# Attention denominators spread by DMA, with GpSimd adding the probability tiles and applying the reciprocals

## The chip, the cores and the metric

The kernel runs on one core of one Trainium2 chip. The metric is the device time of one execution in microseconds (us). All data are float32 in DRAM at the start and the end; many products take operands rounded to fp32r.

## What is computed

For 16 sequences of 512 tokens by 256 channels: a layer norm, then latent attention of 16 heads of 64 (with a rotary turn of queries and keys), and a mixture of 8 experts whose tokens are dealt out by a balanced assignment. Their sum with the input is the output. The part that the change touches:

```python
q = _apply_rope_subspace(q, DR)
k = _apply_rope_subspace(k, DR)
scores = jnp.einsum('bhqd,bhkd->bhqk', q, k) * scale
attn = jax.nn.softmax(scores, axis=-1)
out = jnp.einsum('bhqk,bhkd->bhqd', attn, v)
out = out.transpose(0, 2, 1, 3).reshape(b, s, H * DH)
out = out @ w_out.T + residual
...
x = x + attention(xn) + experts(xn)
```

## The kernel before, in words

Three stages run one after the other. `layer_norm_stage` takes four sequences at a time: VectorE computes the statistics (L119, L125), GpSimd the rows of scales (L178 to L194), VectorE the normed tile (L147), and ScalarE a second half, the "base" rows `x * scale + bias` that hold the input and the residual (L204). SyncE loads the next four sequences once both halves of a sequence are ready (L90 to L98) and then stores both halves to `rows_scratch` (L103). The stage also gives the router's scores.

`attention_stage` is written engine by engine, with semaphores; the order of work on each engine is the order of its `body`. A body is one sequence: four value tiles, then eight pairs of heads `p`, then the output products. Within pair `g = 8 b + p` the work is pipelined over three pairs: scores, exponentials and value products of pair `g`, the row maxima of pair `g + 1`, and projection and rotation of pair `g + 2`.

- TensorE: `maxima` (L546, four quarter steps j = 0 to 3), `project` (L485 to L487, for k and q), `scores` (L564, L565), `times_v` (L575), `denominators` (L587), `den_merged` (L594), and `out_pair` (L615). Before step j it waits until VectorE has reduced step j - 1 (`m_read`).
- VectorE: `reduce` (L933, takes the maxima from PSUM), `rotate` (L940), `k_rest` (L924) and `q_rest` (L929), which subtract the rounded half from the operand, and the softmax denominators: a 32x32 block transpose of the sums (L948, `den_rows`), the reciprocal (L952), a second transpose that spreads it (L954), and the product with the attention output (L961, `normalise`). Between them stand the router's steps, one link of a bisection in each of 14 of every 16 pairs: `route_take` (L835 to L837) at a pair's end and `route_ask` (L825 to L828) at the next one's start. The last two sequences have none.
- GpSimd: `q_rest` (L1043), `sum_k` (L1056) and `sum_q` (L1050), the rotated operands, each from two SBUF tiles; in two pairs of a sequence also the rest of a 128x1024 tile (L1038).
- ScalarE: the exponentials (L737), the rounding of q and k (L727, L730), and the copy of the transposed maxima (L718).
- SyncE issues the DMAs: `cross` (L417, L418) swaps neighbouring partitions of the rotated tile, `stack` (L431, L432) lays operands on top of one another, `spread_maxima` (L438).

The denominators come from a product with ones, into four groups of 32 partitions (head and half), two key tiles accumulated in each:

```python
for half in range(TQ // 2):
    for head in range(2):
        for j in range(2):
            r = 32 * (2 * head + j)
            last = T.matmul(xb[r:r + 32], t["ones"][:, 0:32], probs[:, p % 2, 2 * half + j, head],
```

A ring of two PSUM tiles carries the scores to ScalarE; `xb` is one PSUM bank shared by projections, denominators and router sums, in the fixed order of `x_order`.

`ffn_stage` then runs the experts. The change does not touch it.

## Time and profile before

| what | value |
|---|---|
| time, median of 3 runs | 3257.4 us (3252.59 to 3260.29) |
| the profiled execution, its own time | 3254.68 us |
| its span | 3252.8 us |
| layer-norm stage, until the attention stage's first load | 140.1 us |
| attention stage | about 2690 us |
| experts | about 425 us |
| TensorE matmul busy | 2807.8 us, 86% of the span |
| VectorE busy | 2105.6 us, 65% |
| ScalarE busy | 1174.9 us, 36% |
| GpSimd busy | 871.4 us, 27% |
| mean granted TensorE clock | 0.914 of full speed |

Read it so: the busy shares say how much of the span an engine had an instruction under way, not which engine sets the pace. In the attention stage, which holds 128 pairs of heads, the pace is set by a cycle that runs through several engines. The timeline of one pair shows it: rows are instructions in order of time, and the bracket at a row's end is how long its engine had stood idle and who ended that.

### The profile page before, as it was taken

To read this page: it belongs to the slowest core of one execution; us is meant where nothing else is said; L and a number is where in the kernel's file an instruction comes from. 1 tells how busy PE (TensorE), PEld (TensorE's weight loads), DVE (VectorE), ACT (ScalarE), POOL (GpSimd) and SP (SyncE) were. 2 spreads that over 40 slices of the span, in tenths; PEclk is the share of its full clock that TensorE was granted. 3 is DMA by queue.
4 is the path that set the end of the run, shared out by engine and by line. 5 is a ranking of instruction groups with operands and counts; after the bars stand their busy time and mean duration, and the time that the engine had idled before them with its cause. 6 is when DMAs were issued, how large, how long until landed. Compare 5 with 4: busy or idle time off the path is not lost. (4 is left out here: it accounts for less than half of the span.)

```text
span 3252.8 us, 43436 instructions
## 1 busy us (share of the span) xinstructions
PE 2807.8 (86%) x12978; PEld 1713.7 (53%) x12978; DVE 2105.6 (65%) x3174; ACT 1174.9 (36%) x1575; POOL 871.4 (27%) x657
## 2 busy tenths in 40 slices
PE   3579988998889888988898889888988887599998
PEld 1244545554545455545454545454545453388887
DVE  4468675867586758675867586758675545256665
ACT  3434343434343434343434343434343322133332
POOL 2122221212121212121213121312132433234433
PEclk8779999999999999999999999999999888799999
DMA  6322221222122212222222222222223322232431
GB/s 221 141 65 69 59 69 56 68 59 67 57 69 59 66 57 69 59 66 58 68 59 66 60 66 60 65 60 66 62 62 59 55 50 49 60 117 92 126 114 39
DMA packets 161957, 234.92 MB, mean 72 GB/s; under 512 B 34096, under 2 KB 79152, under 8 KB 161712
## 3 DMA queue, kind: packets, MB, share of 16 engines
q1 hardware_dynamic: 151344, 206.80, 22.2%
q0 software_dynamic: 10368, 25.21, 2.4%
q8 instruction: 110, 1.80, 0.2%
q14 instruction: 135, 1.11, 0.1%
HBM read 63.59 MB, written 33.59 MB: 30 GB/s over the span
## 5 line engine op out<-in xcount | busy, mean ns | idle before, releaser
L737 ACT ACTIVATE at_probs<-at_ring 128x1024 f32<-128x1024 f32 x512 | 525.4, 1026 | 777.9 <-PE at_ring L565 777.8
L933 DVE TENSOR_REDUCE at_mx<-at_maxima 128x2 f32<-128x1024 f32 x512 | 624.0, 1219 | 166.0 <-PE at_maxima L546 161.7
L575 PE MATMUL at_out<-at_probs,at_V 128*64 128x512 f32 x2048 | 624.9, 742 | 0.8 <-DVE at_oT L961 0.8
L546 PE MATMUL at_maxima<-at_kA,at_qC 128*128 128x512 f32 x1024 | 374.5, 449 | 210.7 <-DVE at_mx L933 171.7
L1056 POOL TENSOR_TENSOR at_kr<-at_rot,at_crossed 128x512 f32<-128x512 f32 x128 | 164.2, 1283 | 1308.1 <-DMA at_crossed<-at_rot 1308.1
L564 PE MATMUL at_ring<-at_qC,at_kA 128*128 128x512 f32 x1024 | 437.6, 427 | 27.1 <-issue 27.1
L565 PE MATMUL at_ring<-at_qD,at_kB 65*128 65x512 f32 x1024 | 423.6, 414 | 0.0
L546 PEld LDWEIGHTS at_maxima<-at_kA,at_qC 128*128 128x128 f32 x1024 | 181.0, 200 | 365.9 <-DVE at_mx L933 204.2
L575 PEld LDWEIGHTS at_out<-at_probs,at_V 128*64 128x64 f32 x2048 | 153.3, 166 | 396.4 <-issue 388.2
L940 DVE TENSOR_TENSOR at_rot<-at_mixed,at_turns 128x1024 f32<-128x1024 f32 x256 | 313.5, 1225 | 56.8 <-PE at_mixed L487 42.7
L924 DVE TENSOR_TENSOR at_kA<-at_kr,at_kA 64x512 fp32r<-64x512 f32 x256 | 204.8, 800 | 195.3 <-ACT at_kA L730 187.8
L727 ACT CAST at_qC<-at_qr 64x512 fp32r<-64x512 f32 x256 | 157.7, 616 | 417.3 <-POOL at_qr L1050 414.2
L1050 POOL TENSOR_TENSOR at_qr<-at_rot,at_crossed 128x512 f32<-128x512 f32 x128 | 162.0, 1266 | 346.2 <-DVE at_qD L929 295.3
L587 PE MATMUL at_mixed<-at_probs,ones 128*32 128x512 f32 x2048 | 246.2, 598 | 9.2 <-DVE at_rt_work L857 9.2
L564 PEld LDWEIGHTS at_ring<-at_qC,at_kA 128*128 128x128 f32 x1024 | 207.7, 203 | 77.3 <-issue 32.2
L1043 POOL TENSOR_TENSOR at_qD<-at_qr,at_qC 64x512 fp32r<-64x512 f32 x128 | 212.1, 1657 | 107.7 <-ACT at_kA L730 107.5
L565 PEld LDWEIGHTS at_ring<-at_qD,at_kB 65*128 65x128 f32 x1024 | 207.7, 203 | 43.4
L615 PE MATMUL at_maxima<-at_wo,at_oT 128*128 128x256 f32 x1024 | 228.9, 382 | 0.0
L615 PEld LDWEIGHTS at_maxima<-at_wo,at_oT 128*128 128x128 f32 x1024 | 192.0, 190 | 37.8 <-issue 13.0
L1274 PE MATMUL ff_ps_o<-ff_w,ff_hh 128*128 128x256 f32 x1536 | 201.8, 283 | 9.3 <-DVE ff_hh L1365 9.3
L1274 PEld LDWEIGHTS ff_ps_o<-ff_w,ff_hh 128*128 128x128 f32 x1536 | 197.5, 188 | 20.5 <-DVE ff_hh L1365 12.0
L948 DVE STREAM_TRANSPOSE at_rec<-at_mixed 128x512 f32<-128x512 f32 x128 | 91.8, 717 | 136.9 <-PE at_mixed L587 124.7
(163 smaller groups left out, 3479.4 us busy)
## 6 DMA issues: line engine op xcount, KB each, us to landing
at_crossed<-at_rot SPq DMA_DIRECT2D x512, 128.0 KB, 2.0
at_qC<-at_qC SPq DMA_DIRECT2D x256, 128.0 KB, 2.2
at_kB<-at_kA SPq DMA_DIRECT2D x256, 128.0 KB, 2.4
rows_scratch<-ln_zb SPq DMA_DIRECT2D x16, 1024.0 KB, 8.5
at_zr<-rows_scratch SPq DMA_DIRECT2D x32, 512.0 KB, 3.5
ff_raw<-in_w SPq DMA_DIRECT2D x16, 1024.0 KB, 8.0
ln_x<-in_x SPq DMA_DIRECT2D x16, 512.0 KB, 3.8
rows_scratch<-at_zr SPq DMA_DIRECT2D x16, 512.0 KB, 3.3
```

Source lines behind the costliest of these rows:

```text
L546: last = T.matmul(mb[:, i], qC[:, par, head, q * P:(q + 1) * P], kA[:, par, head], start=True, stop=True)
L564: T.matmul(slot[:, head], kA[:, par, head, keys], qC[:, par, head], start=True, stop=False)
L565: last = T.matmul(slot[:, head], kB[0:DH + 1, par, head, keys], qD[0:DH + 1, par, head], start=False, stop=True)
L575: last = T.matmul(po[head * DH:(head + 1) * DH], V[:, kt, h * DH:(h + 1) * DH], probs[:, p % 2, kt, head], start=(kt == 0), stop=(kt == TQ ...
L587: last = T.matmul(xb[r:r + 32], t["ones"][:, 0:32], probs[:, p % 2, 2 * half + j, head], start=(half == 0), stop=(half == TQ // 2 - 1))
L615: last = T.matmul(mb[:, q // 2, (q % 2) * D:(q % 2 + 1) * D], oT[:, p, q * P:(q + 1) * P], wo[:, p], start=(p == 0 and q % 2 == 0), stop=( ...
L737: A.activation(probs[:, p % 2, kt], ring[ring_local(b, "S", p, kt) % 2][:], ACT.Exp, scale=SCALE).then_inc(ring_read, 1)
L924: V_.tensor_tensor(kA[o, par, head], kr[s], kA[s, par, head].bitcast(F32), ALU.subtract).then_inc(alo_ready, 1)
L933: V_.tensor_reduce(mx[:, 2 * j:2 * j + 2], mb[:], AX.X, ALU.max, negate=True).then_inc(m_read, 1)
L940: V_.tensor_tensor(rot[:, 0 if what == "q" else 1], xb[:].unsqueeze(1).broadcast_to([P, 2, S]), turns[:], ALU.mult).then_inc(x_read, 1)
L1043: G.tensor_tensor(qD[0:DH, p % 2, 0], qr[0:DH], qC[0:DH, p % 2, 0].bitcast(F32), ALU.subtract).then_inc(qlo_ready, 1)
L1274: last = T.matmul(acc(q), xx, ww, start=(f == 0 and m == 0 and q % 2 == 0), stop=(f == NF - 1 and m == 2), skip_group_check=True)
```

## The change

What it does:

- The denominators of a pair are now computed from `halves`: GpSimd adds probability tiles 0 and 1, and 2 and 3 (`add_half`, two adds of 128x1024), and TensorE makes four products of 32 columns where it made eight. They stand behind the last value product and wait for both adds. The second add stands behind `sum_q` on GpSimd.
- ScalarE copies the sums to SBUF (`sums_copied`) and the attention output as well (`out_copied`), at the end of its pair and ahead of the next pair's exponentials.
- SyncE gathers the four rows of sums into a 128x16 tile by four DMAs (`gather_sums`), VectorE adds two by two and takes the reciprocal (`reciprocals(g)`), and two DMAs, out to a DRAM scratch and back to 128 partitions, spread it (`rows_of_reciprocals`, `spread_reciprocals`). They are one pair late.
- GpSimd multiplies the output by it in place (`normalise`). Both transposes, the merging product and the product on VectorE are gone.
- The base rows are no longer computed and stored in the layer-norm stage. ScalarE computes them in the attention stage from the input (`residual`, in pair 6).
- The router's work tile is renumbered to save space; its steps are the same.

```diff
                     sp.wait_ge(sem["z_ready"], GB * i + k + 1)
                     sp.sem_inc(sem["passed"], 1)
-                    sp.wait_ge(sem["base_ready"], GB * i + k + 1)
-                    sp.sem_inc(sem["passed"], 1)
                     if not last:
                         load(i + 1, k)
...
-                    sp.dma_start(t["rows_by_seq"][GB * i + k], zb[:, k]).then_inc(sem[f"stored{k}"], 16)
+                    sp.dma_start(t["rows_by_seq"][GB * i + k][:, :, 0:D], zb[:, k]).then_inc(sem[f"stored{k}"], 16)
...
+                nc.vector.tensor_copy(t["base_rows"][:, :, bass.ds(GB * TQ * i, GB * TQ)],
+                                      rows[:, 1:3].rearrange("p w g t -> p w (g t)")).then_inc(sem["base_ready"], 1)
...
-                            last = nc.scalar.activation(zb[:, j, q, D:2 * D], x[:, j, q], ACT.Identity,
-                                                        bias=rows[:, 2, j, q:q + 1], scale=rows[:, 1, j, q:q + 1])
-                        last.then_inc(sem["base_ready"], 1)
...
+            def gather_sums(xs, g, p):
+
+                sp.wait_ge(rec_ready, g + REC0)
+                sp.sem_inc(reload, 1)
+                sp.wait_ge(x_read, x_at(xs, ("den", p)) + 1)
+                sp.sem_inc(reload, 1)
+                for r in range(4):
+                    sp.dma_start(den_col[:, r], den[32 * r:32 * r + 1].rearrange("o (p c) -> o p c", c=QC)).then_inc(den_gathered, 16)
+
+            def rows_of_reciprocals(g):
+
+                sp.wait_ge(rec_loaded, 16 * g + 16 * REC0)
+                sp.sem_inc(reload, 1)
+                sp.wait_ge(rec_ready, g + 1 + REC0)
+                sp.sem_inc(reload, 1)
+                sp.dma_start(t["rec_rows"].rearrange("h (p c) -> p h c", c=QC), rec_col[:]).then_inc(rec_row, 16)
+
+            def spread_reciprocals(g):
+
+                sp.wait_ge(o_done, g + O0)
+                sp.sem_inc(reload, 1)
+                sp.wait_ge(rec_row, 16 * (g + 1) + 16 * REC0)
+                sp.sem_inc(reload, 1)
+                sp.dma_start(rec[:], t["rec_rows"].unsqueeze(1).broadcast_to([2, DH, S])).then_inc(rec_loaded, 16)
...
+                    if p:
+                        gather_sums(xs, g - 1, p - 1)
                     if not last or p + 2 < PAIRS:
-                        for what in ("k", "q"):
-                            cross(x_at(xs, (what, p + 2)), what, g + 2)
+                        cross(x_at(xs, ("k", p + 2)), "k", g + 2)
+                    if p:
+                        rows_of_reciprocals(g - 1)
+                    if not last or p + 2 < PAIRS:
+                        cross(x_at(xs, ("q", p + 2)), "q", g + 2)
+                    if p:
+                        spread_reciprocals(g - 1)
                     if p == 0:
                         sp.wait_ge(res_stored, 16 * b + STORED0)
...
-                        sp.dma_start(zr[:], t["rows_by_seq"][b][:, :, D:2 * D]).then_inc(res_loaded, 16)
+                        sp.dma_start(zr[:], t["x"][b].rearrange("(t p) d -> p t d", p=P)).then_inc(res_loaded, 16)
+                g = PAIRS * b + PAIRS - 1
+                gather_sums(xs, g, PAIRS - 1)
+                rows_of_reciprocals(g)
+                spread_reciprocals(g)
...
-            def denominators(b, xs, p):
+            def denominators(b, xs, g, p):
                 pe.wait_ge(x_read, x_at(xs, ("den", p)))
-                pe.wait_ge(ring_read, ring_at(b, "S", p, TQ - 1) + 1)
-                for half in range(TQ // 2):
+                pe.wait_ge(halves_added, 2 * g + 2 + HALVES0)
+                for half in range(2):
                     for head in range(2):
-                        for j in range(2):
-                            r = 32 * (2 * head + j)
-                            last = T.matmul(xb[r:r + 32], t["ones"][:, 0:32], probs[:, p % 2, 2 * half + j, head],
-                                            start=(half == 0), stop=(half == TQ // 2 - 1))
+                        r = 32 * (2 * head + half)
+                        last = T.matmul(xb[r:r + 32], t["ones"][:, 0:32], halves[:, half, head], start=True, stop=True)
                 last.then_inc(x_full, 1)
-
-            def den_merged(xs, p):
-
-                pe.wait_ge(x_read, x_at(xs, ("sum", p)))
-                T.matmul(xb[:, 0:S // 32], t["merge"][:], rec[:, ::32], start=True, stop=True).then_inc(x_full, 1)
...
+            def residual(b):
+                act.wait_ge(base_taken, b + 1)
+                act.wait_ge(res_loaded, 16 * b + 16)
+                for q in range(TQ):
+                    last = A.activation(zr[:, q], zr[:, q], ACT.Identity, bias=base[:, 1, q:q + 1], scale=base[:, 0, q:q + 1])
+                last.then_inc(base_ready, 1)
...
+                    act.wait_ge(halves_added, 2 * (g - 1) + HALVES0)
                 A.activation(probs[:, p % 2, kt], ring[ring_local(b, "S", p, kt) % 2][:], ACT.Exp, scale=SCALE).then_inc(ring_read, 1)
+
+            def sums_copied(xs, g, p):
+                act.wait_ge(x_full, x_at(xs, ("den", p)) + 1)
+                act.wait_ge(den_gathered, 64 * g + 64 * REC0)
+                A.copy(den[:], xb[:]).then_inc(x_read, 1)
+
+            def out_copied(b, g, p):
+                act.wait_ge(pv_full, g + 1 + PV0)
+                if p == 0:
+                    act.wait_ge(out_full, b + OUT0)
+                A.copy(oT[:, p], po[:]).then_inc(o_copied, 1)
...
+                    out_copied(b, g, p)
+                    sums_copied(xs, g, p)
...
-            def den_rows(xs, g, p):
-                dve.wait_ge(x_full, x_at(xs, ("den", p)) + 1)
-
-
-                dve.wait_ge(o_done, g + O0)
-                V_.transpose(rec[:], xb[:]).then_inc(x_read, 1)
-
-            def reciprocals(xs, g, p):
-                dve.wait_ge(x_full, x_at(xs, ("sum", p)) + 1)
-                V_.reciprocal(rec_col[:], xb[:, 0:S // 32]).then_inc(x_read, 1)
-                dve.wait_ge(x_read, x_at(xs, ("sum", p)) + 1)
-                V_.transpose(rec[:], rec_col[:].unsqueeze(2).broadcast_to([P, S // 32, 32])).then_inc(rec_step, 1)
-
-            def normalise(b, last, g, p):
-                dve.wait_ge(rec_step, g + 1)
-                dve.wait_ge(pv_full, g + 1 + PV0)
-                if p == 0:
-                    dve.wait_ge(out_full, b + OUT0)
-                V_.tensor_tensor(oT[:, p], po[:], rec[:], ALU.mult).then_inc(o_done, 1)
+            def reciprocals(g):
+                dve.wait_ge(den_gathered, 64 * (g + 1) + 64 * REC0)
+                V_.tensor_tensor(den_sum[:], den_col[:, 0::2], den_col[:, 1::2], ALU.add).then_inc(den_summed, 1)
+                dve.wait_ge(den_summed, g + 1)
+                dve.wait_ge(rec_row, 16 * g + 16 * REC0)
+                V_.reciprocal(rec_col[:], den_sum[:]).then_inc(rec_ready, 1)
...
+            def normalise(g, p):
+                pool.wait_ge(rec_loaded, 16 * (g + 1) + 16 * REC0)
+                pool.wait_ge(o_copied, g + 1 + O0)
+                G.tensor_tensor(oT[:, p], oT[:, p], rec[:], ALU.mult).then_inc(o_done, 1)
+
+            def add_half(b, xs, g, p, half):
+
+                pool.wait_ge(ring_read, ring_at(b, "S", p, 2 * half + 1) + 1)
+                if half == 0 and not (isinstance(g, int) and g == 0):
+                    pool.wait_ge(x_full, (x_at(xs, ("den", p - 1)) if p else xs[0] - 1) + 1)
+                G.tensor_tensor(halves[:, half], probs[:, p % 2, 2 * half], probs[:, p % 2, 2 * half + 1],
+                                ALU.add).then_inc(halves_added, 1)
...
+                    add_half(b, xs, g, p, 0)
                     if ahead:
                         sum_k(g + 2)
                         sum_q(g + 2)
+                    add_half(b, xs, g, p, 1)
+                    if p:
+                        normalise(g - 1, p - 1)
```

On SyncE, in pair 1 of a sequence, before (rows on registers are left out here and below; L438 spreads the maxima, L431 and L432 stack, L417 and L418 cross, first k and then q):

```order
L438 DMA at_qD<-at_mrows 1x8x128
L431 DMA at_qC<-at_qC 64x512
L432 DMA at_kB<-at_kA 64x512
L417 DMA at_crossed<-at_rot 64x512
L418 DMA at_crossed<-at_rot 64x512
L417 DMA at_crossed<-at_rot 64x512
L418 DMA at_crossed<-at_rot 64x512
```

and with the change, up to the next pair's first stacking:

```order
L437 DMA at_qD<-at_mrows 1x8x128
L430 DMA at_qC<-at_qC 64x512
L431 DMA at_kB<-at_kA 64x512
L447 DMA at_den_col<-at_den 128x1x4 x4
L416 DMA at_crossed<-at_rot 64x512
L417 DMA at_crossed<-at_rot 64x512
L455 DMA rec_scratch<-at_rec_col 128x2x4
L416 DMA at_crossed<-at_rot 64x512
L417 DMA at_crossed<-at_rot 64x512
L463 DMA at_rec<-rec_scratch 128x1x512
```

Six DMAs are new: four gather the sums ahead of the k crossing, one writes the reciprocals between the k and the q crossing, and one reads them back behind the q crossing.

On GpSimd, pairs 1 and 2 of a sequence, before:

```order
L1043 TENSOR_TENSOR at_qD<-at_qr,at_qC 64x512
L1056 TENSOR_TENSOR at_kr<-at_rot,at_crossed 128x512
L1050 TENSOR_TENSOR at_qr<-at_rot,at_crossed 128x512
L1043 TENSOR_TENSOR at_qD<-at_qr,at_qC 64x512
L1056 TENSOR_TENSOR at_kr<-at_rot,at_crossed 128x512
L1050 TENSOR_TENSOR at_qr<-at_rot,at_crossed 128x512
```

and with the change, pair 1 and the start of pair 2:

```order
L1075 TENSOR_TENSOR at_qD<-at_qr,at_qC 64x512
L1100 TENSOR_TENSOR at_halves<-at_probs 128x1024
L1088 TENSOR_TENSOR at_kr<-at_rot,at_crossed 128x512
L1082 TENSOR_TENSOR at_qr<-at_rot,at_crossed 128x512
L1100 TENSOR_TENSOR at_halves<-at_probs 128x1024
L1093 TENSOR_TENSOR at_oT<-at_oT,at_rec 128x512
L1075 TENSOR_TENSOR at_qD<-at_qr,at_qC 64x512
```

Two adds of the probability tiles and the product with the reciprocals have come in: one add ahead of the sum for k, the other and the product behind the sum for q.

## Rows read from the trace of the kernel before

**Rows 1.** The page, parts 1 and 3: busy time, and the hardware DMA queue.
```profile
PE 2807.8 (86%) x12978; PEld 1713.7 (53%) x12978; DVE 2105.6 (65%) x3174; ACT 1174.9 (36%) x1575; POOL 871.4 (27%) x657
...
q1 hardware_dynamic: 151344, 206.80, 22.2%
```

**Rows 2.** Timeline, VectorE, one pair (start us, us, engine, line, operation, out<-in, xcount [idle<-releaser]).
```profile
1687.49 1.23 DVE L933 TENSOR_REDUCE at_mx<-at_maxima 128x2 f32<-128x1024 f32 x1 [0.22 <-PE at_maxima L546]
...
1691.21 1.23 DVE L940 TENSOR_TENSOR at_rot<-at_mixed,at_turns 128x1024 f32<-128x1024 f32 x1
...
1693.22 0.71 DVE L954 STREAM_TRANSPOSE at_rec<-at_rec_col 128x512 f32<-128x512 f32 x1
1693.97 0.69 DVE L961 TENSOR_TENSOR at_oT<-at_out,at_rec 128x512 f32<-128x512 f32 x1
...
1695.89 0.69 DVE L929 TENSOR_TENSOR at_qD<-at_qr,at_qC 64x512 fp32r<-64x512 f32 x1
...
1699.21 0.68 DVE L924 TENSOR_TENSOR at_kA<-at_kr,at_kA 64x512 fp32r<-64x512 f32 x1 [1.37 <-ACT at_kA L730]
...
1700.38 0.66 DVE L837 TENSOR_TENSOR at_rt_cur<-at_rt_cur,at_rt_step 128x1 int32<-128x1 int32 x1
...
1703.12 0.72 DVE L948 STREAM_TRANSPOSE at_rec<-at_mixed 128x512 f32<-128x512 f32 x1 [0.57 <-PE at_mixed L587]
1703.87 0.69 DVE L924 TENSOR_TENSOR at_kA<-at_kr,at_kA 64x512 fp32r<-64x512 f32 x1
1704.77 1.23 DVE L933 TENSOR_REDUCE at_mx<-at_maxima 128x2 f32<-128x1024 f32 x1 [0.21 <-PE at_maxima L546]
```

**Rows 3.** Timeline and windows (us, PE, PEld, DVE, ACT, POOL busy, clock, DMA), TensorE.
```profile
1713.11 0.73 PE L546 MATMUL at_maxima<-at_kA,at_qC 128*128 128x512 f32 x2 [1.79 <-DVE at_mx L933]
1713.78 4.49 PE L575 MATMUL at_out<-at_probs,at_V 128*64 128x512 f32 x12
...
1660.80 2.79 PE L575 MATMUL at_out<-at_probs,at_V 128*64 128x512 f32 x12
...
1677.00:1684.00 7.00, 6.76 (x19) 1.98 (x23) 5.30 (x12) 1.14 (x2) 3.03 (x2) 0.53 0.17 37
```

**Rows 4.** Timeline, TensorE: the maxima transpose of two pairs without routing.
```profile
1773.27 0.27 PE L551 MATMUL at_maxima<-ident,at_mx 128*8 128x128 f32 x1
...
1790.48 0.27 PE L551 MATMUL at_maxima<-ident,at_mx 128*8 128x128 f32 x1
```

**Rows 5.** Timeline, SyncE queue, GpSimd and ScalarE: crossing, exponential, rotated sum.
```profile
1656.98 0.59 SPq L418 DMA_DIRECT2D at_crossed<-at_rot  x1
...
1659.22 1.27 POOL L1056 TENSOR_TENSOR at_kr<-at_rot,at_crossed 128x512 f32<-128x512 f32 x1 [29.00 <-DMA at_crossed<-at_rot]
...
1690.52 1.03 ACT L737 ACTIVATE at_probs<-at_ring 128x1024 f32<-128x1024 f32 x1 [0.38 <-PE at_ring L565]
...
1696.75 1.26 POOL L1050 TENSOR_TENSOR at_qr<-at_rot,at_crossed 128x512 f32<-128x512 f32 x1 [2.54 <-DVE at_qD L929]
```

**Rows 6.** Timeline, GpSimd beside VectorE, and the source view of L837 (ns min/median/max).
```profile
1431.33 2.35 POOL L1038 TENSOR_TENSOR at_cl<-at_h,at_cl 128x1024 fp32r<-128x1024 f32 x1 [5.96 <-ACT at_cl L711]
...
1431.72 2.51 DVE L924 TENSOR_TENSOR at_kA<-at_kr,at_kA 64x512 fp32r<-64x512 f32 x1
...
1699.26 1.76 POOL L1043 TENSOR_TENSOR at_qD<-at_qr,at_qC 64x512 fp32r<-64x512 f32 x1 [1.25 <-ACT at_kA L730]
...
L837 DVE TENSOR_TENSOR at_rt_cur<-at_rt_cur,at_rt_step x77: 158/660/673, 226.7 to 2366.2; 128x1 int32<-128x1 int32 x77
```

**Rows 7.** Timeline, layer-norm stage: normed tiles, ScalarE base rows and the next loads.
```profile
28.15 5.26 DVE L147 TENSOR_SCALAR ln_zb<-ln_x,ln_mv,ln_rows 128x256 f32<-128x256 f32 x16 [9.96 <-POOL ln_rows L194]
...
29.41 4.04 ACT L204 ACTIVATE ln_zb<-ln_x,ln_rows 128x256 f32<-128x256 f32 x8
...
31.76 8.89 SPq L90 DMA_DIRECT2D ln_x<-in_x  x4
```

**Rows 8.** Timeline, TensorE: output products of five pairs.
```profile
1638.55 8.88 PE L615 MATMUL at_maxima<-at_wo,at_oT 128*128 128x256 f32 x40
```

More of the change, by code:

```diff
@@ L293, in attention_stage @@
         mx = sb("mx", [P, MROWS])
+        base = sb("base", [P, 2, TQ])
         mrows = sb("mrows", [MROWS, P], R)
         probs = sb("probs", [P, 2, TQ, 2, S])
-        rec_col = sb("rec_col", [P, S // 32])
+        QC = S // P
+        den = sb("den", [P, S])
+        den_col = sb("den_col", [P, 4, QC])
+        den_sum = sb("den_sum", [P, 2, QC])
+        rec_col = sb("rec_col", [P, 2, QC])
         rec = sb("rec", [P, S])
+        halves = sb("halves", [P, 2, 2, S])
         oT = sb("oT", [P, PAIRS, S])
@@ L364, in x_order @@
                 order += [("k", p + 2), ("q", p + 2)] if ahead else []
-                order += [("sum", p - 1)] if p else []
                 order += [("total", p)] if kind in TOTALS and TOTALS[kind] + p < SUMS else []
@@ L368, in x_order @@
                 order += [("den", p)]
-            return order + [("sum", PAIRS - 1)]
+            return order
         ROUNDS = len(SHIFTS)
@@ L867, in route_choose @@
                 prefix(xs, 0)
[L868 to L870 removed]
+                link(V_.tensor_scalar(w[:, 2], w[:, 2], one[:, 6:7], None, ALU.is_lt))
+                link(V_.tensor_tensor(w[:, 2], w[:, 2], w[:, 5], ALU.mult))
+                link(V_.tensor_tensor(w[:, 6], w[:, 2], w[:, 1], ALU.add))
                 dve.sem_inc(rt_list, 1)
@@ L988, in body @@
                     if p:
-                        reciprocals(xs, g - 1, p - 1)
-                        normalise(b, last, g - 1, p - 1)
+                        reciprocals(g - 1)
                     red(2)
@@ L1408, in build @@
             "order": order,
+            "rec_rows": nc.dram_tensor("rec_scratch", (2, S), F32).ap(),
             "out": out,
```

109 lines of the change are left out of this document (50 added, 59 removed).

## The prediction

> **What bounds the kernel now.** I read the page first. TensorE is busy 86% of the span, VectorE 65%, GpSimd 27% [rows 1]; the averages make the change look natural, because it moves work from the two fuller engines to the emptiest. Then I read the timeline of one pair of heads, and the shares turn out not to be the point. The attention stage repeats 128 pairs, and a pair with routing lasts from one first reduction to the next, 1687.49 to 1704.77, so 17.28 us [rows 2]. The reader is to see a closed cycle there: first reduction, rotation of q (ends 1692.44), second transpose, normalising product, third reduction, subtraction for q (1695.89 to 1696.58), the sum for q on GpSimd (begins 1696.75, 1.26) [rows 5], rounding on ScalarE, subtraction for k (1699.21), routing, first transpose (with 0.57 of waiting), subtraction for k, and the next first reduction. TensorE waits inside it: 1.79 us for the third reduction before the last maxima, and the twelve value products behind that wait take 4.49 us where the same twelve take 2.79 elsewhere, with a granted clock of 0.53 in such a stretch, close to its level of 1.2 GHz [rows 3]. A pair without routing lasts as long, 17.21 us [rows 4], because there TensorE with its wait and its slow clock closes the cycle.
>
> Third, I looked for what GpSimd does to VectorE. While GpSimd ran a 2.35 us subtraction from 1431.33, a 0.69 us subtraction that VectorE began at 1431.72 took 2.51 us: it ended 0.55 after GpSimd's would have [rows 6]. L837 works on one element per partition, takes 0.158 us at least and 0.660 in the median; the one at 1700.38 ends at 1701.04, just after GpSimd's L1043 at 1701.02 [rows 2, 6]. So a VectorE instruction with two SBUF operands waits for the end of a GpSimd instruction that is under way. This decides the forecast.
>
> **What the change takes off.** Per pair: two transposes (0.71 and 0.72) and a product (0.69) of VectorE, the wait of 0.57 before the first transpose [rows 2], four of the eight sum products and the merging product on TensorE. The last two are not on the cycle where VectorE sets it, and I cost them at nothing there; if they were, they would give some 1 us of TensorE's work.
>
> **What it adds, as a schedule of one routed pair.** Time 0 is the first reduction.
> - The q rotation ends at 5.0, as now (1692.44 less 1687.49). The second exponential ends at 1691.55 [rows 5], that is 4.1, and releases GpSimd's first add. Nearest row for its 128x1024: 2.35 us [rows 6]. It holds until 6.4.
> - The new add of the gathered sums, two SBUF operands, is ready at 5.0 and waits to 6.4. It and the reciprocal of 8 columns are not in the trace; L837's 0.16 [rows 6] is the nearest below and 0.71 for 512 columns [rows 2] above. I take 0.2 each, since the size is near L837's: 6.85.
> - SyncE must issue the reciprocals' DMA before the q crossing. A crossing issue takes 0.59 on its queue and its data release GpSimd 2.24 after that issue began (1656.98 to 1659.22) [rows 5]. With one issue more and the first half of the crossing (about 0.55 each), the second half is issued at 8.0, landed at 10.25. The sum for q runs to 11.5. Today it ends at 1698.01 [rows 5], which is 10.5: what VectorE sheds is more than eaten up by then, by 1.0.
> - ScalarE's leg from there to the subtraction for k is 1.2 (1698.01 to 1699.21) [rows 2, 5]: ready at 12.7. But GpSimd has started the second add at 11.5 and holds until 13.85. The subtraction runs 13.9 to 14.6.
> - GpSimd's normalising product (1.26, by the size of the sum for q [rows 5]) starts behind it, to 15.85; L837 waits for it and ends at 16.05. GpSimd's subtraction for q of the next pair (1.27 without a wait) then holds to 17.3, and `route_ask`, whose first instruction has two SBUF operands, starts only there. Its 1.5 us (1701.04 to 1702.55, what lies between L837 and the transpose's wait) end at 18.8; the subtraction for k at 19.5. The next first reduction: 19.6.
>
> So a routed pair goes from 17.3 to 19.6 with TensorE at full clock. **Clock.** TensorE would have ended the first scores at about 17 (sums from 13.9, then four steps of 0.6 to 0.9) and wait till nearly 21 for the first reduction, longer than the 1.79 that today is followed by a clock of 0.53 [rows 3]. Its leg from the first reduction to the q projection (maxima, scores, projection) is 2.2 us at full clock, hidden beside VectorE's 2.5; at half it is 4.4 and the pair grows by 1.25, the rest going into the wait for the first add. I take about half of it: 20.3, or **+3.0 us**.
>
> A pair without routing: subtraction 14.6, product 15.85, subtraction for k 16.6; TensorE's maxima stand behind the sums, which wait for the second add (13.85), and end near 15.5. That is 16.65 at full clock and about 18.3 at half; I take 17.7, +0.5. The first pair of a sequence has no reciprocals; there I take +1.1 (the subtraction for q waits for the sum for k, that for k for the second add, `route_ask` for GpSimd's subtraction).
>
> **The sum.** 14 of the 16 sequences route, in all 7 pairs behind the first of an even one and in 5 of an odd one: 84 pairs at +3.0 are +252. 16 first pairs at 1.1 are +18. 28 pairs without routing at 0.5 are +14. The two 128x1024 subtractions per sequence and ScalarE's base rows (8 of them 4.04 us [rows 7], so 2 us per sequence) meet a fuller schedule; between 0 and 2 us each over 16 sequences, I take +10, as most lie beside TensorE's wait. The end of a sequence: the last reciprocals need two copies, four gathers, two DMAs out and back at 2.2 or more each and the product, some 12.5 us; seven pairs' output products cover 12.4 (8.88 for five) [rows 8]. I cost it at nothing; without that cover it costs 16 times what sticks out. **Layer norm:** the next loads are issued over 8.89 us as ScalarE's base rows finish [rows 7]; VectorE's normed tiles take 5.26 from 28.15 and would release the last load by 33.5 [rows 7]. That brings the statistics, and all behind them, some 4.5 forward in each of three turns, and the stage's last stores of half the size end about 5 earlier: -19 (from -8, if the stores' queue hides it, to -25). Together 252 + 18 + 14 + 10 - 19 = +275 on the profiled execution's own 3254.68 us: **3530 us**. The median of the runs is 2.7 above that execution, which I neglect.
>
> **A queue price.** The reciprocals' DMA has 256 pieces of 16 bytes, 16 for each engine, ahead of the crossing. A packet of the hardware queue took 0.076 us on average (22.2% of 16 times 3252.8, by 151344) [rows 1]; at that price the crossing lands up to 1.2 later, at zero not at all. I take nothing, small packets being nearer to no time, and keep +100 for the upper end. The Trainium skill, DMA: Bandwidth & Descriptors, Queues, rings and completion order, has descriptors of one engine consumed in ring order; by that the crossing does stand behind the small pieces and the sum would be about 3630, while the trace so far shows no such mix.
>
> **Rivals.**
> - *Port free* (faster): the blocking is rare or GpSimd's adds fall beside reductions. Then the steps above end at 5.0, reciprocals 5.45, crossing 8.85, sum 10.1, subtraction for k 11.3 to 12.0, routing 2.2, subtraction: 15.0, against 17.3. 84 times -2.3 is -193, 28 unrouted pairs at -2.3 too (TensorE loses its 1.79 and some of the slow clock) -64, and -19: about 2980. For it: two transposes truly leave. Against it: rows 6, and that the adds are released by the very exponentials and sums that VectorE's steps follow. It decides if L837's median falls to 0.16. The Trainium skill, SBUF — State Buffer, Who interferes with whom, calls the pair of ports an exclusive lock for a whole instruction; by that this rival is out, and the trace agrees (2.51 for 0.69).
> - *Half price* (slower by 50 to 150, 3300 to 3400): the clock recovers and the order of waits is kinder at one of the four places.
> - *TensorE bound at 1.2 GHz* (slower by 420, 3680): with waits at three places a pair the clock stays low. Its work today is 17.21 less 1.79 of waiting and 1.70 of slow products [rows 3, 4], 13.7; less 0.9 for half the sums, times 1.6 (4.49 by 2.79), plus some 1.5 of waits, it is 22 for each pair, 4.7 more on the routed ones.
> - *No change*: what leaves VectorE and what blocks it cancel, within 0.2%.
>
> **How the numbers follow.** My forecast has 0.58, half price 0.13, TensorE bound 0.09 (all slower, 0.80), no change 0.04, port free 0.16. The range runs from half price to the clock case: 3340 to 3690, with some 0.2 outside, mostly below. A measurement of this kernel can tell about 0.2% from no change.
>
> **What would show it.** Right: pairs of 19.5 to 21 us; GpSimd's adds of 2.35; the subtraction for k (L924 before) at 1.8 us or more and L837 and L825 stretched; the new add of sums at 1.5; the sum for q beginning 5 to 6 us after the q rotation; TensorE waiting 3 us or more for the first reduction. Wrong in the lock: those instructions keep 0.69, 0.16 and 0.17. Wrong in the DMA step: the crossing lands later than 3.5 after the reciprocal. Wrong in all: pairs under 17 us.

## The result, and the profile after

The changed kernel takes 3666.5 us in the median (3664.97 to 3668.4, 4 runs) beside 3258.8 for the kernel before on the same chip: a ratio of **1.1255 [1.1236, 1.1275]**, slower. The forecast was 3530, with 3340 to 3690 as its range: the sign and the range held, and the size was 136 us short. The page, parts 1, 3 and 6:

```profile
span 3665.4 us, 43808 instructions
...
PE 2792.5 (76%) x11698; PEld 1764.3 (48%) x11698; DVE 2133.7 (58%) x2938; ACT 1309.6 (36%) x1831; POOL 1602.5 (44%) x1041
...
q1 hardware_dynamic: 276384, 233.51, 22.6%
...
at_qC<-at_qC SPq DMA_DIRECT2D x256, 128.0 KB, 3.5
```

and of the page of the kernel before, part 6:

```profile
at_qC<-at_qC SPq DMA_DIRECT2D x256, 128.0 KB, 2.2
```

VectorE lost two transposes and a product a pair, and is as many us busy as before (2133.7 against 2105.6 [rows 1]): what left came back as waiting inside its other instructions. The stacking transfer `at_qC` lands 3.5 us after its issue in the median, where it took 2.2 before.

One routed pair of the changed kernel on VectorE, to be held beside [rows 2]: the end of the pair before it, its first reduction (1729.19), and on to the reciprocal (start us, us, engine, line, operation, tiles, idle before it and its releaser). Then GpSimd and SyncE's queue over the same stretch:

```profile
1723.50 1.65 DVE L971 TENSOR_TENSOR at_kA<-at_kr,at_kA 64x512 fp32r<-64x512 f32 x1 [3.83 <-ACT at_kA L754]
...
1725.63 0.16 DVE L884 TENSOR_TENSOR at_rt_cur<-at_rt_cur,at_rt_step 128x1 int32<-128x1 int32 x1
...
1727.54 1.72 DVE L971 TENSOR_TENSOR at_kA<-at_kr,at_kA 64x512 fp32r<-64x512 f32 x1 [0.24 <-DVE at_rt_cnt L875]
1729.19 1.21 DVE L980 TENSOR_REDUCE at_mx<-at_maxima 128x2 f32<-128x1024 f32 x1
...
1734.78 1.75 DVE L992 TENSOR_TENSOR at_den_sum<-at_den_col 128x8 f32<-128x8 f32 x1
1736.66 0.20 DVE L995 RECIPROCAL at_rec_col<-at_den_sum 128x8 f32<-128x8 f32 x1
```

```profile
1722.26 2.35 POOL L1100 TENSOR_TENSOR at_halves<-at_probs 128x1024 f32<-128x1024 f32 x1
1727.45 1.26 POOL L1093 TENSOR_TENSOR at_oT<-at_oT,at_rec 128x512 f32<-128x512 f32 x1 [2.85 <-DMA at_rec<-rec_scratch]
...
1734.13 2.38 POOL L1100 TENSOR_TENSOR at_halves<-at_probs 128x1024 f32<-128x1024 f32 x1 [3.73 <-ACT at_probs L769]
...
1740.25 1.27 POOL L1082 TENSOR_TENSOR at_qr<-at_rot,at_crossed 128x512 f32<-128x512 f32 x1 [2.52 <-DMA at_crossed<-at_rot]
1741.47 2.35 POOL L1100 TENSOR_TENSOR at_halves<-at_probs 128x1024 f32<-128x1024 f32 x1
1746.68 1.27 POOL L1093 TENSOR_TENSOR at_oT<-at_oT,at_rec 128x512 f32<-128x512 f32 x1 [2.85 <-DMA at_rec<-rec_scratch]
```

```profile
1736.96 0.38 SPq L455 DMA_DIRECT2D rec_scratch<-at_rec_col  x1
1737.61 0.48 SPq L416 DMA_DIRECT2D at_crossed<-at_rot  x1
1738.14 0.59 SPq L417 DMA_DIRECT2D at_crossed<-at_rot  x1
1739.25 0.59 SPq L463 DMA_DIRECT2D at_rec<-rec_scratch  x1
1742.78 0.50 SPq L430 DMA_DIRECT2D at_qC<-at_qC  x1
```

Read the three together. GpSimd's add of 1722.26 ends at 1724.61. VectorE's subtraction for k, begun at 1723.50, ends at 1725.15, 0.54 behind it. The sum of 8 columns at 1734.78 takes 1.75 us and ends at 1736.53, where the add ends at 1736.51. These are the two blocks of the forecast. But L884 runs in 0.16 at 1725.63, where the forecast had it wait for GpSimd's product: the product is not there yet. It starts at 1727.45 and holds the next subtraction for k instead (1727.54, 1.72 us, ending 0.55 behind it). In the following pair it starts at 1746.68, 7.4 us behind the issue of the spread (1739.25; I call so the DMA that reads the reciprocals back into 128 partitions), and the next pair's stacking transfers, issued at 1742.78, travel while the spread is still under way.

The waits of the changed kernel (us in total, times, longest):

```profile
POOL at_oT L1093 <- DMA at_rec<-rec_scratch: 586.6, 128, 19.5
...
PE at_maxima L581 <- DVE at_mx L980: 234.9, 144, 7.6
PE at_maxima L581 <- DMA at_qC<-at_qC: 234.5, 93, 5.7
...
PE at_mixed L621 <- POOL at_halves L1100: 119.0, 77, 10.2
...
PE at_maxima L643 <- POOL at_oT L1093: 96.7, 16, 24.1
```

The same of the kernel before (busy us and mean ns of one, then idle before them and what ended it):

```profile
L546 PE MATMUL at_maxima<-at_kA,at_qC 128*128 128x512 f32 x1024 | 374.5, 449 | 210.7 <-DVE at_mx L933 171.7 <-DMA at_qC<-at_qC 38.9
```

TensorE's wait for the stacking transfers was 38.9 us. The last row of the changed kernel is the end of a sequence: TensorE waits some 6 us for the last product, 16 times, and the eight output products that follow run slowly: 3.78 us at 2033.65, when 56 before them took 12.35, so 1.76 for eight.

### The profile page after: what moved, and what is told of

Same layout as the page of the kernel before. It is cut to its first block and busy times, and to the rows that moved or that the text cites. A ratio compares the mean times of both kernels' runs of the same rounds, so it can differ in the third digit from the quotient of the medians.

```text
span 3665.4 us, 43808 instructions
## 1 busy us (share of the span) xinstructions
PE 2792.5 (76%) x11698; PEld 1764.3 (48%) x11698; DVE 2133.7 (58%) x2938; ACT 1309.6 (36%) x1831; POOL 1602.5 (44%) x1041
## 5 line engine op out<-in xcount | busy, mean ns | idle before, releaser
L1100 POOL TENSOR_TENSOR at_halves<-at_probs 128x1024 f32<-128x1024 f32 x256 | 606.1, 2368 | 699.9 <-ACT at_probs L769 670.3
L581 PE MATMUL at_maxima<-at_kA,at_qC 128*128 128x512 f32 x1024 | 415.4, 492 | 476.7 <-DVE at_mx L980 234.9
L610 PE MATMUL at_out<-at_probs,at_V 128*64 128x512 f32 x2048 | 587.4, 703 | 0.0
L971 DVE TENSOR_TENSOR at_kA<-at_kr,at_kA 64x512 fp32r<-64x512 f32 x256 | 316.8, 1238 | 435.3 <-ACT at_kA L754 398.6
L581 PEld LDWEIGHTS at_maxima<-at_kA,at_qC 128*128 128x128 f32 x1024 | 204.5, 225 | 653.6 <-DMA at_qC<-at_qC 294.1
L600 PE MATMUL at_ring<-at_qD,at_kB 65*128 65x512 f32 x1024 | 451.6, 441 | 0.0
L1093 POOL TENSOR_TENSOR at_oT<-at_oT,at_rec 128x512 f32<-128x512 f32 x128 | 169.8, 1326 | 586.6 <-DMA at_rec<-rec_scratch 586.6
L643 PE MATMUL at_maxima<-at_wo,at_oT 128*128 128x256 f32 x1024 | 253.4, 410 | 96.7 <-POOL at_oT L1093 96.7
L643 PEld LDWEIGHTS at_maxima<-at_wo,at_oT 128*128 128x128 f32 x1024 | 206.4, 204 | 147.3 <-POOL at_oT L1093 103.2
L992 DVE TENSOR_TENSOR at_den_sum<-at_den_col 128x8 f32<-128x8 f32 x128 | 190.3, 1487 | 127.0 <-DMA at_den_col<-at_den 126.9
L621 PE MATMUL at_mixed<-at_halves,ones 128*32 128x512 f32 x1024 | 145.5, 641 | 146.5 <-POOL at_halves L1100 119.0
```

What stands on the lines that cost most here:

```text
L581: last = T.matmul(mb[:, i], qC[:, par, head, q * P:(q + 1) * P], kA[:, par, head], start=True, stop=True)
L600: last = T.matmul(slot[:, head], kB[0:DH + 1, par, head, keys], qD[0:DH + 1, par, head], start=False, stop=True)
L610: last = T.matmul(po[head * DH:(head + 1) * DH], V[:, kt, h * DH:(h + 1) * DH], probs[:, p % 2, kt, head], start=(kt == 0), stop=(kt == TQ ...
L643: last = T.matmul(mb[:, q // 2, (q % 2) * D:(q % 2 + 1) * D], oT[:, p, q * P:(q + 1) * P], wo[:, p], start=(p == 0 and q % 2 == 0), stop=( ...
L971: V_.tensor_tensor(kA[o, par, head], kr[s], kA[s, par, head].bitcast(F32), ALU.subtract).then_inc(alo_ready, 1)
L992: V_.tensor_tensor(den_sum[:], den_col[:, 0::2], den_col[:, 1::2], ALU.add).then_inc(den_summed, 1)
```

## The experiments

Each ran in 3 rounds beside the kernel before (medians 3250 to 3263 us). Several chips were used, so differences below go by the ratios. In e1, e2, e5, e6 and e7 the reciprocals are not used for the output; these runs price the transfer and are no kernels to keep.

| run | us | ratio to before |
|---|---|---|
| changed kernel | 3666.5 | 1.1255 [1.1236, 1.1275] |
| e1 spread from 128 rows | 3487.0 | 1.07 [1.0661, 1.0739] |
| e2 spread of 16 bytes | 3498.0 | 1.0748 [1.0693, 1.0802] |
| e3 sum by a reduction | 3539.7 | 1.0876 [1.0844, 1.0907] |
| e4 no sums on GpSimd | 3433.4 | 1.0546 [1.0522, 1.057] |
| e5 spread of two rows of x | 3658.4 | 1.1266 [1.1237, 1.1295] |
| e6 spread of 16 rows | 3500.6 | 1.0751 [1.0716, 1.0785] |
| e7 e1, e3 and e4 together | 3192.7 | 0.9814 [0.9784, 0.9845] |
| e8 layer-norm part alone | 3235.4 | 0.9946 [0.993, 0.9962] |
| e9 e8 and a later product | 3099.3 | 0.9491 [0.9472, 0.951] |
| e10 four copies | 3488.5 | 1.0701 [1.0671, 1.0731] |
| e11 second sum earlier | 3718.6 | 1.1392 [1.1369, 1.1415] |
| e12 four copies behind q | 3314.2 | 1.0166 [1.0139, 1.0192] |

### The spread transfer: e1, e2, e5, e6

The source of the spread (L463) was changed, and with it what is read (here and below the ends `.then_inc(...)` and some conditions around the lines are left out; e2 also sets the rest of `rec` to 1.0 once):

```diff
-sp.dma_start(rec[:], t["rec_rows"].unsqueeze(1).broadcast_to([2, DH, S]))
+# e1: 128 rows of x, one for each partition
+sp.dma_start(rec[:], t["x"][0].rearrange("(p a) d -> p (a d)", a=TQ)[:, 0:S])
+# e2: the same rows, 16 bytes of each
+sp.dma_start(rec[:, 0:4], t["x"][0].rearrange("(p a) d -> p (a d)", a=TQ)[:, 0:4])
+# e5: two rows of x, each to 64 partitions
+sp.dma_start(rec[:], t["x"][0].rearrange("(h a) d -> h (a d)", h=2)[:, 0:S].unsqueeze(1).broadcast_to([2, DH, S]))
+# e6: 16 rows of x, each to 8 partitions
+sp.dma_start(rec[:], t["x"][0].rearrange("(p a) d -> p (a d)", p=16)[:, 0:S].unsqueeze(1).broadcast_to([16, 8, S]))
```

> The 256 KB that are read into rec come from 128 different rows of the input instead of two rows read by 64 partitions each; the values of the denominators are thereby left out of the output. Theory D (the spread is slow because 64 partitions read the same 2 KB of DRAM, 7.4 us from issue to the product on GpSimd, and it holds the stacking DMAs behind it): it lands in about 3 us, the stacking DMAs return from 3.5 to 2.2 us, TensorE's 234 us of waits for them and the 6 us a sequence at the output products shrink; 3666 falls to 3510 to 3580. Rival B (the price is that of the bytes): nothing moves, 3650 to 3680. Rival L (the shared port alone made the loss): nothing moves.

> The DMA that spreads the reciprocals carries 16 bytes a partition and the rest of rec stays 1.0, so the output is not normalised: the whole price of the spread's bytes. Theory D: 3480 to 3560, at or a little below the run with distinct rows. Rival B: this one falls by 100 or more while the one with distinct rows stays. Rival L: within 20 us of 3666.

> Edit: as the changed kernel, but the spread reads two rows of 2 KB of the input x, each read by 64 partitions, in place of the two rows of the scratch that were written just before; same bytes, same sharing, same waits. It leaves out that the denominators are used. Theory S (what is slow is that 64 partitions read the same 2 KB): 3645 to 3690 us, GpSimd's product about 7.4 us behind the spread's issue, stacking transfers landing after 3.5 us. Rival W (what is slow is the scratch, which was written a moment before, or where it lies; the run with 128 different rows of x had changed that too): as that run, 3470 to 3510 us, spread landing after 2.7 us.

> Edit: as the changed kernel, but the spread reads 16 rows of x, each read by 8 partitions (the changed kernel: 2 rows by 64; the earlier run: 128 rows by one, 3487 us). It leaves out that the denominators are used. Theory S, with a cost that falls with the number of partitions on one row: most of the 180 us comes back, 3490 to 3550 us, spread landing in 2.7 to 3.5 us. Rival T (any sharing is slow): 3640 to 3690 us.

The spread as written costs 181 us (e1, which came out a little under its range); its 256 KB cost nothing by themselves (e2 is no faster than e1), nor does it matter that the scratch was written just before (e5 is as slow as the change). With 16 rows 164 of them are back. I read this at first as I had expected it: many partitions on one row are slow. The runs do not carry that, since e1, e2 and e6 changed the outermost dimension of the transfer as well, from 2 to 128 or 16. The view that tells the two apart is the DMA share in a stretch in which the spread is alone in flight, at the end of a sequence. The changed kernel (us from:to, length, busy of PE, PEld, DVE, ACT, POOL, clock, DMA share, GB/s):

```profile
2029.00:2030.00 1.00, 0.00 (x0) 0.00 (x0) 0.00 (x0) 0.00 (x0) 0.00 (x0) 1.00 0.13 51
2030.00:2031.00 1.00, 0.00 (x0) 0.00 (x0) 0.00 (x0) 0.00 (x0) 0.00 (x0) 1.00 0.13 49
```

The same view of the fullest half microsecond of e1, whose outermost dimension is 128, and of e10 (below), where it is 8 and 16 partitions read one row:

```profile
1761.50:1762.00 0.50, 0.50 (x4) 0.42 (x4) 0.00 (x0) 0.00 (x0) 0.00 (x0) 1.00 0.93 315
```

```profile
1722.00:1722.50 0.50, 0.00 (x0) 0.00 (x0) 0.00 (x0) 0.00 (x0) 0.00 (x0) 1.00 0.53 205
```

0.13 of 16 engines is two of them, and 256 KB at 51 GB/s take 5 us. One engine moves 51 / 2 = 25.5 GB/s there, 205 / (0.53 x 16) = 24 in e10 and 315 / (0.93 x 16) = 21 in e1: an engine that sends one row 64 times is no slower than one that sends distinct rows. So by the shares **the spread is slow because it runs on two engines of sixteen, not because rows are shared**, and theory S falls as a mechanism although its numbers came in. The Trainium skill, DMA: Bandwidth & Descriptors, Rules for kernel authors, says that the slowest dimension of the access patterns bounds the number of engines, so that an outermost dimension below 16 confines a transfer to as many; the shares of 0.13 for 2 and 0.53 for 8 agree. It rests on these shares; what would show it by time, one row to 64 partitions with an outermost dimension of 16 or more, was not tried.

The rest of the price is paid by other transfers. `at_qC` lands after 3.5 us in the changed kernel and after 2.2 in e1 and e6, and TensorE's wait for it falls from 234.5 us to 5.5 in e1. The likely reason is that a transfer that is spread over more engines than two ends with the last of them, here with those that the spread keeps busy; this was not tested by itself. The first row is of the changed kernel, the two others of e1:

```profile
L643 PE MATMUL at_maxima<-at_wo,at_oT 128*128 128x256 f32 x1024 | 253.4, 410 | 96.7 <-POOL at_oT L1093 96.7
```

```profile
L581 PE MATMUL at_maxima<-at_kA,at_qC 128*128 128x512 f32 x1024 | 398.6, 474 | 365.2 <-DVE at_mx L980 352.6 <-DMA at_qC<-at_qC 5.5
...
L643 PE MATMUL at_maxima<-at_wo,at_oT 128*128 128x256 f32 x1024 | 231.0, 386 | 25.8 <-POOL at_oT L1093 25.7
```

The waits at the ends of the sequences fall from 96.7 to 25.7 as well, and the busy time of the output products (L643) from 253.4 to 231.0. These two are 93 us, about half of the 181. And with the product early enough, the block that the forecast had put on the router's step is there, in each of its 77 instructions (min/median/max ns, e1):

```profile
L884 DVE TENSOR_TENSOR at_rt_cur<-at_rt_cur,at_rt_step x77: 664/673/682, 213.0 to 2552.2; 128x1 int32<-128x1 int32 x77
```

### GpSimd and VectorE: e3, e4, e11

```diff
 # e3
-V_.tensor_tensor(den_sum[:], den_col[:, 0::2], den_col[:, 1::2], ALU.add)
+V_.tensor_reduce(den_sum[:], den_col[:].rearrange("p (h r) c -> p h c r", r=2), AX.X, ALU.add)
```

> The gathered sums are added by a reduction with one SBUF operand instead of an addition with two; the same numbers. Theory L (VectorE waits at this add for GpSimd's first add of the probabilities, 1.49 us in the mean where its shortest is 0.16): the reduction takes 0.2 to 0.3, VectorE's third reduction and TensorE's last maxima come 1.3 earlier, 3666 falls by 80 to 150 to 3515 to 3590. Theory D alone: no more than 20 us. If something else sets the pair, such as the stacking DMAs, the gain is under 40.

```diff
 # e4, denominators(); add_half and its waits are gone
-pe.wait_ge(halves_added, 2 * g + 2 + HALVES0)
+pe.wait_ge(ring_read, ring_at(b, "S", p, TQ - 1) + 1)
...
-last = T.matmul(xb[r:r + 32], t["ones"][:, 0:32], halves[:, half, head], start=True, stop=True)
+for j in range(2):
+    r = 32 * (2 * head + j)
+    last = T.matmul(xb[r:r + 32], t["ones"][:, 0:32], probs[:, p % 2, 2 * half + j, head],
+                    start=(half == 0), stop=(half == TQ // 2 - 1))
```

> The eight products of 32 columns of before are back and GpSimd's two adds of 128x1024 gone; the DMAs and GpSimd's product stay. Theory L: the waits at the sum of the gathered rows (1.49 to 0.2) and at the subtraction for k (1.24 to 0.8) go, and TensorE's 119 us of waits for the adds too, against 0.9 us more of products a pair: 3666 falls by 170 to 300, to 3370 to 3500. Theory D alone: it rises by up to 100 from the extra products. What then stays above 3257 is the price of the DMA way and of the product on GpSimd.

```diff
 # e11, GpSimd's body
 sum_k(g + 2)
+add_half(b, xs, g, p, 1)
 sum_q(g + 2)
-add_half(b, xs, g, p, 1)
```

> Edit: the changed kernel with GpSimd's second sum of probability tiles between its sum of k and its sum of q, not behind both. Theory (the forecast's step: VectorE's subtraction of k waits behind that sum for the port, 1.24 us in the mean where 0.68 is free; and TensorE waits 119 us for the sums): the subtraction comes free, the denominators' products come 1.3 us earlier, but the sum of q, which waits for its crossing anyway (329 us over 111 pairs), moves by 0 to 1 us: 3560 to 3650 us. Rival (the sum of q is what ScalarE's rounding and with it the stacking and the next maxima wait for, 642 us in all, so each step behind it is lost): 3670 to 3800 us.

One instruction of 8 columns costs 123 us (e3; 127 by the bare times) for having two operands in SBUF: 1.487 us in the mean, and 0.16 as a reduction of one operand. It stands ahead of the reciprocal, SyncE's issue and q's crossing. The two adds cost 231 us (e4; 233), although TensorE's four further products a pair are back: the subtraction for k falls from 1.24 to 0.70 in the mean and the sum of 8 columns to 0.34. e11 moves one add and shows the lock by itself. The source view of the two subtractions (ns min/median/max), first in the changed kernel, then in e11:

```profile
L971 DVE TENSOR_TENSOR at_kA<-at_kr,at_kA x256: 684/1641/2005, 153.3 to 3155.3; 64x512 fp32r<-64x512 f32 x128
...
L976 DVE TENSOR_TENSOR at_qD<-at_qr,at_qC x128: 680/687/5796, 155.6 to 3170.1; 64x512 fp32r<-64x512 f32 x128
```

```profile
L971 DVE TENSOR_TENSOR at_kA<-at_kr,at_kA x256: 684/686/1615, 154.3 to 3201.8; 64x512 fp32r<-64x512 f32 x128
...
L976 DVE TENSOR_TENSOR at_qD<-at_qr,at_qC x128: 680/2490/2896, 156.6 to 3216.5; 64x512 fp32r<-64x512 f32 x128
```

The block follows the add from the one to the other, and the kernel gets some 45 us slower, since the sum for q now waits behind the add. The rival's side came in.

### All three, and the rest of the change: e7, e8

> Edit: the three edits measured one by one together: spread from 128 different rows of x, the sum of the halves by a reduction, eight products and no sums on GpSimd. It leaves out that the denominators are used. One by one they gave back 180, 127 and 233 us, 540 in all. Theory C (they give back much the same waits in the pair: the three lie on one chain, and what is left above the kernel before is GpSimd's product, the tail of each sequence and the DMA issues on SP): 3270 to 3380 us. Rival A (the costs add up): 3120 to 3200 us, below the kernel before.

> Edit: the kernel before with the part of the change on the layer norm and the residual alone (rows of half the size written, the residual made by ScalarE from x in the sixth pair of a sequence). Theory: the attention starts 19 us earlier and nothing else moves: 3230 to 3245 us. Rival: the residual on ScalarE and the load of x (4 activations and 512 KB a sequence) take back 1 us or more a sequence: 3250 to 3275 us.

The edits of e1, e3 and e4 together give 470 of the 535 us that they give singly, so the costs nearly add up, and my theory of one shared chain falls. Some overlap was to be expected, since e4 alone already takes most of the wait away that e3 removes (1.487 to 0.34); no run says whether that is the 65 missing. What then remains of the change (copy of `po` by ScalarE, sums through DMA, product on GpSimd, layer norm) is faster than before by 1.9% or some 61 us: 3192.7, of which e8 explains 18 (before less 0.54%). The part on the layer norm is worth what was forecast.

### The extra writes and SyncE's order: e10, e12

```diff
 # e10, on top of e3 and e4 (rec_rows now 2 x 4 x 512)
-sp.dma_start(t["rec_rows"].rearrange("h (p c) -> p h c", c=QC), rec_col[:])
+for n in range(4):
+    sp.dma_start(t["rec_rows"][:, n].rearrange("h (p c) -> p h c", c=QC), rec_col[:])
...
-sp.dma_start(rec[:], t["rec_rows"].unsqueeze(1).broadcast_to([2, DH, S]))
+sp.dma_start(rec[:], t["rec_rows"].rearrange("h n s -> (h n) s").unsqueeze(1).broadcast_to([8, DH // 4, S]))
 # e12, body of SyncE, on top of e10
-rows_of_reciprocals(g - 1)
 cross(x_at(xs, ("q", p + 2)), "q", g + 2)
+rows_of_reciprocals(g - 1)
 spread_reciprocals(g - 1)
```

> Edit: the changed kernel with the sum of the halves by a reduction, eight products and no sums on GpSimd (both measured, together with a spread of 128 different rows, at 3193 us), and, in place of those rows, four copies of the two rows of reciprocals in the scratch, so that 16 partitions read one row; nothing is left out. Theory (sharing of a row is the price, and 1,024 small pieces of 16 bytes in place of 256 cost less than it): 3200 to 3290 us. Rival (the three further transfers of 256 small pieces a pair clog the queues as the shared rows did): 3350 to 3450 us.

> Edit: the kernel with four copies (3489 us), with the four writes of reciprocals issued behind the crossing of q on SP's queue, not ahead of it; the same transfers, nothing left out. Theory Q (the copies cost by their issue: SP is 2.0 us longer on its way to q's crossing, and the sum of q, ScalarE's rounding, the stacking and the next maxima follow it; the pieces and the 16 readers of a row cost little, since the product starts 3.8 us behind the spread's issue): 3190 to 3290 us, GpSimd's wait for q's crossing back from 491 to about 330 us. Rival P (1,024 pieces of 16 bytes a pair clog the queues wherever they stand): 3430 to 3500 us.

SyncE's queue in e10 and in e12 with the sum for q that the crossing releases on GpSimd, one pair each:

```profile
1793.48 2.02 SPq L456 DMA_DIRECT2D rec_scratch<-at_rec_col  x4
1795.77 0.49 SPq L416 DMA_DIRECT2D at_crossed<-at_rot  x1
1796.30 0.59 SPq L417 DMA_DIRECT2D at_crossed<-at_rot  x1
1797.88 0.66 SPq L464 DMA_DIRECT2D at_rec<-rec_scratch  x1
...
1798.40 1.27 POOL L1084 TENSOR_TENSOR at_qr<-at_rot,at_crossed 128x512 f32<-128x512 f32 x1 [3.17 <-DMA at_crossed<-at_rot]
```

```profile
1708.10 0.47 SPq L416 DMA_DIRECT2D at_crossed<-at_rot  x1
1708.62 0.59 SPq L417 DMA_DIRECT2D at_crossed<-at_rot  x1
1709.46 1.96 SPq L456 DMA_DIRECT2D rec_scratch<-at_rec_col  x4
...
1710.76 1.26 POOL L1083 TENSOR_TENSOR at_qr<-at_rot,at_crossed 128x512 f32<-128x512 f32 x1 [1.25 <-DMA at_crossed<-at_rot]
```

e10 lies 289 us above e7. The four issues take 2.02 us ahead of the crossing; moved behind it, 174 us come back with the same transfers, and GpSimd's wait for q's crossing falls from 490.7 to 236.8 us. The move takes the small pieces out of the crossing's way as well, so the time alone does not say whether the issues or the pieces were dear; the rows do. From the issue of the crossing's second half to the sum for q it is 2.10 us in e10 (1796.30 to 1798.40), with 1,024 pieces ahead, and 2.14 in e12 (1708.62 to 1710.76), with none; over all sums that waited for it the medians are 2.12 and 2.15. So e10's loss was mostly SyncE's time, not clogged queues. Both sides of e10 missed: it is slower than even the rival's 3450, and the rival's reason does not hold. 115 us above e7 remain in e12, and its time is a little over the range: TensorE waits 312.4 us for `at_qC` (73.0 in e7), issued only once SyncE's wait for the written rows is over. What the 115 consist of was not taken apart.

### The other way to the same aim: e9

```diff
 # ScalarE, at a pair's end, as in the changed kernel
+A.copy(oT[:, p], po[:]).then_inc(o_copied, 1)
 # VectorE
 reciprocal
-second transpose; oT = po * rec
 red(2); total; q_rest; red(3)
+second transpose; oT = oT * rec
 k_rest(g + 2, p + 2, 0)
```

> Edit: the layer-norm part of the change (measured alone: 3235 us) on the kernel before, and of the rest only this: ScalarE copies po into oT behind the last product with V, as in the changed kernel, and VectorE makes the second transposition of the reciprocals and the product behind the fourth reduction, where it stands idle for 1.37 us [rows 2] waiting for ScalarE's rounding, not ahead of the third. No DMA, no GpSimd work and no sum is added. Theory (what the change set out to shorten, VectorE's 1.4 us ahead of the third reduction, is on the path in each of 112 pairs, TensorE waits 1.79 us for it [rows 3], and the slow clock behind the wait goes too): 1.4 to 1.8 us a pair, 3035 to 3085 us. Rival (another chain, from the crossing by GpSimd's sum to ScalarE's rounding, sets the pair at once): less than 0.5 us a pair, 3180 to 3235 us.

At 3099.3 us this beats both kernels, and leaves nothing out. By the ratios it is 4.6% or 148 us below e8, 1.3 for each of 112 pairs, a little short of the 1.4 expected. VectorE, and GpSimd's subtraction for q (e9):

```profile
1604.59 0.26 DVE L962 RECIPROCAL at_rec_col<-at_mixed 128x16 f32<-128x16 f32 x1 [0.49 <-PE at_mixed L588]
1604.76 1.16 DVE L943 TENSOR_REDUCE at_mx<-at_maxima 128x2 f32<-128x1024 f32 x1
...
1606.75 1.23 DVE L943 TENSOR_REDUCE at_mx<-at_maxima 128x2 f32<-128x1024 f32 x1
1608.01 0.71 DVE L966 STREAM_TRANSPOSE at_rec<-at_rec_col 128x512 f32<-128x512 f32 x1
1608.75 0.69 DVE L969 TENSOR_TENSOR at_oT<-at_oT,at_rec 128x512 f32<-128x512 f32 x1
1609.48 1.74 DVE L934 TENSOR_TENSOR at_kA<-at_kr,at_kA 64x512 fp32r<-64x512 f32 x1
```

```profile
1609.40 1.27 POOL L1055 TENSOR_TENSOR at_qD<-at_qr,at_qC 64x512 fp32r<-64x512 f32 x1 [1.25 <-ACT at_kA L724]
```

The third reduction follows the reciprocal at once, and TensorE waits 0.27 us for it where it waited 1.79 [rows 3]. Over the whole run its value products and maxima, first before and then in e9:

```profile
L575 PE MATMUL at_out<-at_probs,at_V 128*64 128x512 f32 x2048 | 624.9, 742 | 0.8 <-DVE at_oT L961 0.8
```

```profile
L569 PE MATMUL at_out<-at_probs,at_V 128*64 128x512 f32 x2048 | 498.2, 607 | 0.0
...
L540 PE MATMUL at_maxima<-at_kA,at_qC 128*128 128x512 f32 x1024 | 374.0, 448 | 102.7 <-DMA at_qC<-at_qC 68.8 <-DVE at_mx L943 33.4
```

The wait for VectorE's maxima falls from 171.7 to 33.4 us, and the value products behind it from 624.9 to 498.2, with a granted clock of 0.947 in the mean against 0.914 before. The last row of VectorE says what is in the way now: the subtraction for k takes 1.74 where 0.69 is free, ending 0.55 behind GpSimd's subtraction for q of 1609.40.

## Why the forecast had the right sign and too small a size

- **The cycle and what leaves it.** Right: e9 takes the same 1.4 us off the same place and the pair shrinks.
- **The lock.** Right in its two main places: sum of 8 columns 1.487 us in the mean (forecast 1.5), subtraction for k 1.64 in the median (forecast 1.8 or more), adds 2.37 (2.35). e3, e4 and e11 show it. The crossing is right too: the sum for q begins 3.4 us behind the reciprocal in the median, as added up.
- **The router's steps behind GpSimd's product.** Missed: L884 stayed at 0.159 us in the median and the first instruction of `route_ask` (L872) at 0.167. The product waited for the spread. In e1 the block appears on L884, at 0.673 in the median and never under 0.664.
- **TensorE waiting 3 us or more for the first reduction.** This sign did not come: it waited for that reduction in 33 pairs, 1.5 us in the median. Its wait at the pair's start is for the stacking transfer ahead of the first maxima, in 99 pairs, 2.3 in the median.
- **GpSimd's product with no wait for its transfer.** This is the step that failed. The forecast placed the product at 14.6 with no wait and put two DMAs at "2.2 or more each"; the spread takes 7.4 us, which costs 181 us, as a clog for the stacking transfers and at the sequence's end. With the spread of e1, as fast as the sum had assumed, the kernel takes 3487 where the sum said 3530: the rest of the sum was 43 us too high, and that only as a balance of two misses (see the pairs).
- **The end of a sequence, at nothing.** Missed, by the same transfer: about 6 us of waiting and, where I read it, 2 of slow products in each of 16; 1.6 of waiting in e1.
- **Pairs.** From one first reduction to the next, the 70 routed stretches inside a sequence take 20.0 us in the mean where they took 17.5: 2.5 more, forecast 3.0. The pairs without routing were put far too low: the one of [rows 4], from transpose to transpose, takes 18.2 to 23.2 in the seven odd sequences that route, 20.7 in the mean, where the forecast had 17.7. In sum, from the very first reduction (178.94 before, 160.37 after) the 14 sequences that route end at 2425.68 before and 2739.55 after, 332 us more, where the terms of the forecast give some 283; the last two, up to their last first reduction (2772.55 and 3162.78), grow by 76, where it has some 10. In e1 the same stretches grow by 206 and 42. So without the slow spread the routed sequences were forecast 77 us too dear and the last two 32 too cheap, and that the two cancel in part is luck. Why pairs without routing grow so much was not tried.
- **The rival nearest in number.** *TensorE bound at 1.2 GHz* said 3680, and 3666 came; its mechanism did not. Routed pairs take 20.0 us and not its 22, the granted clock over the sequences that route is 0.87 (0.92 before), and e4 takes 231 us off although it gives TensorE more to do.
- **Layer norm, -19.** Right: the attention stage's first load is issued at 120.95, not at 140.1, and e8 gives 18.
- **The queue price** of the small pieces, +0 to +100: nothing at the crossing, as the sum took it. It lands 2.11 us behind its issue in the median with 256 pieces ahead, 2.12 in e10 with 1,024 and 2.15 in e12 with none. What is dear is the issue time ahead of the crossing, 174 us for the place of four issues.

## What to carry to other kernels

Before work goes to an idle engine, look at what that engine locks: a VectorE instruction of a few elements with two SBUF operands waited out the rest of GpSimd's 2.4 us (1.75 in the median), and one with a single operand did not. Of a transfer, read not only the bytes but over how many DMA engines its outermost dimension spreads it, in the DMA share of a stretch where it is alone; a slow one can delay the transfers beside it. And if an engine's work is in the way, first look whether it can stand later on the same engine: that gave 4.6% here, where the whole change, moving it away, cost 12.6%.

## What the runs showed of the hardware that was not expected

- A transfer with an outermost dimension of 2 kept 0.13 of the 16 DMA engines busy at 51 GB/s; one of 8 reached 0.53 at 205, one of 128 0.93 at 315.
- With the first of these in every pair, 128 KB transfers issued on the same queue landed after 3.5 us in the median, and after 2.2 with one of 128 in its place (e1).
- A crossing landed as soon with 1,024 pieces of 16 bytes ahead of it on its queue as with none (2.12 and 2.15 us), while four issues ahead of it took 2.02 us of SyncE's time.
- `tensor_reduce` over one SBUF operand ran in 0.16 us in the place where `tensor_tensor` over two took up to 3.8.
